# Four stage changes of a graph-convolution and expert kernel rebuilt: row pairs inside edge batches, early reads, weights split ahead, no output scratch

### Which function is being tuned?

```python
# x [6250, 256]; 200000 edges sorted by dst; 8 experts, top 2
def gcn_conv(x, src, dst, ew, W, b):
    deg = segment_sum(ew, dst, N)
    dis = where(deg > 0, rsqrt(maximum(deg, 1e-12)), 0)
    norm = dis[src] * ew * dis[dst]
    return segment_sum(norm[:, None] * (x @ W)[src], dst, N) + b
def gnn(x):                       # with a self loop of weight 1 per node
    h = relu(gcn_conv(x, ..., W1, b1))          # 256 -> 64
    z = relu(gcn_conv(h, ..., W2, b2))          # 64 -> 32
    return sigmoid(relu(z @ Wd1 + bd1) @ Wd2 + bd2)
def ffn(x):                       # D = 256, F = 1024
    shared = gelu(x @ W1s + b1s) @ W2s + b2s
    rw = softmax(x @ Wr); topw, topi = top_k(rw, 2); topw /= sum(topw)
    priv = einsum(gelu(einsum(x, W1p) + b1p), W2p) + b2p
    return shared + einsum(priv, mask of topw)
x = x + gnn(layernorm(x))
x = x + ffn(layernorm(x))
```

### What does the change do?

First stage: 7 row pairs are projected ahead of the batches and 6 inside them, in an order of tiles that frees the middle of the buffer first; moments of 12 tiles are taken earlier, node degrees in the last batch. Dense stage: the second tile's store waits until the missed edges' messages are in; adjacency tile 0 is read back at the end of the stage. Merged stage: the missed edges' records are read before the tiles; the counts of rows per expert, the down weights of experts 0 and 1 and the first tail rows are handled within the last pair; the sums are stored to the output. Routed stage: weights are split two experts ahead, at the end of an expert; the row split no longer waits for the last add, the marks do; units are added to the output with a bounds check, and the copy at the end is gone.

```diff
-    acc_dram = nc.dram_tensor("result_sums", (NP + UT, D), f32).ap()
...
-        pairs_of = [range(k, min(k + 2, NB)) for k in range(0, NB, 2)]
+        WIDE0, WIDE1 = (at_g - at_z) // (D * 4) // 2 * 2, -(-(at_dis_end - at_z) // (D * 4)) // 2 * 2
+        WIDE1 += 2 * ((WIDE1 * D * 4) < at_dis_end - at_z)
+        order = [*range(WIDE0, WIDE1), *range(WIDE0), *range(WIDE1, NB)]
+        pairs_of = [order[k:k + 2] for k in range(0, NB, 2)]
         NPAIR = len(pairs_of)
-        PRE = 12
+        FIRST, PRE = 7, 13
+        assert all(b == a + 1 for a, b in pairs_of[:-1]) and WIDE0 + 2 * PRE <= WIDE1
+
+        def turn_bank(k):
+            return 0 if FIRST <= k < PRE else 4 + (k - (k >= PRE) * PRE) % 2
+
+        def product_bank(k):
+            return 1 if FIRST <= k < PRE else 6 + (k - (k >= PRE) * PRE) % 2
...
-            xpart = [(0, 12), (12, 24), (24, 36), (36, XA), (XA, NB)]
+            xpart = [(WIDE0, WIDE0 + 6), (WIDE0 + 6, WIDE0 + 14), (WIDE0 + 14, WIDE1), (0, WIDE0), (WIDE1, XA), (XA, NB)]
...
-            moments = [(12 + 6 * k, 18 + 6 * k) for k in range(5)] + [(XA, NB)]
-            assert len(moments) + 2 == NBATCH and 2 * PRE <= 24
+            moments = [order[12 + 6 * k:18 + 6 * k] for k in range(5)] + [order[42:]]
+            assert len(moments) + 2 == NBATCH and PRE - FIRST <= len(moments) and 2 * FIRST <= 14
...
+                    k = FIRST + b - 1
+                    if FIRST <= k < PRE:
+                        act.wait_ge(s_pp, k + 1)
+                        keep_raw(act, k).then_inc(s_pk, 1)
...
+                    k = FIRST + b
+                    if k < PRE:
+                        act.wait_ge(s_pt, k + 1)
+                        copy_turned(act, k).then_inc(s_pc, 1)
...
+                moments_of(order[0:12])
...
-                row_pairs(0, 3)
+                row_pairs(0, 2)
...
-                row_pairs(7, PRE + 1)
-                pe.wait_ge(s_pk, PRE)
+                row_pairs(3, FIRST + 1)
+                pe.wait_ge(s_pk, FIRST)
...
+                        if a == 1 and b == NBATCH - 1:
+                            pe.wait_ge(s_pk, PRE)
+                            pe.wait_ge(s_wp, NBATCH)
+                            for h in range(2):
+                                for q in range(2):
+                                    last = pe.matmul(bank[1][:, P + h * CB:P + (h + 1) * CB], S[:, 2 * q + h, :], cdeg[:, q, :], start=(q == 0), stop=(q == 1))
+                            last.then_inc(s_degn, 1)
+                    k = FIRST + b
+                    if k < PRE:
+                        pe.wait_ge(s_pc, k + 1)
+                        if k > FIRST:
+                            pe.wait_ge(s_pk, k)
+                        project(pe, k).then_inc(s_pp, 1)
...
+                    pool.wait_ge(s_stored, 16)
...
+                pool.wait_ge(s_t, ZONED - PRE)
                 pool.memset(missed1[:, :, :], 0.0).then_inc(s_clear, 1)
-                pool.wait_ge(s_st1, 16)
                 pool.wait_ge(s_trip, 1)
-                m1.gather(pool)
+                m1.gather(pool, s_st1)
...
+                tile_out(0)
+                sp.wait_ge(m1.s_msg, 16)
+                for t in range(1, NB):
                     tile_out(t)
-                for k in range(3):
+                assert (NB - 3) % 3 == 1
+                sp.wait_ge(s_st[1], 16 * len(range(1, NB, 3)))
+                sp.wait_ge(s_sp, NB - 2)
+                sp.dma_start(A[1][:, :, :].rearrange("p h d -> p (h d)"), adj_dram[0]).then_inc(s_tile0, 16)
+                for k in (0, 2):
...
+        s_zr0 = sem("first_tail_zeroed")
+        s_acc = [sem(f"sums_stored{k}") for k in range(XRING)]
+        mid = Region(at_t, at_t_end)
+        w2r = mid.tile("w2_parts", [P, 2, 2, KF, D], f32r)
...
+                    if n == 2:
+                        sp.dma_start(out[v * UT:v * UT + n * P, :].rearrange("(h p) d -> p h d", p=P), x1[:, v % XRING, 0:n, :]).then_inc(s_acc[v % XRING], 16)
+                    else:
+                        sp.dma_start(out[v * UT:N, :], x1[0:N - v * UT, v % XRING, 0, :]).then_inc(s_acc[v % XRING], 16)
...
-                adjacency(0)
+                m2.load(sp)
+                sp.wait_ge(s_st2, 16)
+                adjacency(1)
                 sp.dma_start(raws[0][0][:, :, :], w1s.rearrange("(k p) f -> p k f", p=P)).then_inc(s_raw, 16)
                 sp.dma_start(raws[0][1][:, :, :], w2s.rearrange("(k p) d -> p k d", p=P)).then_inc(s_raw, 16)
-                adjacency(1)
                 rows_in(0)
-                sp.wait_ge(s_st2, 16)
-                m2.load(sp)
...
+                        if v2 == NU - 1:
+                            pe.wait_ge(s_both, NU + 1)
+                            pe.matmul(tot_ps, ones[:, :], accb[:, 1 - (NU - 1) % 2, 0, :], start=True, stop=True).then_inc(s_tot, 1)
                         if v2 == 0:
                             pe.wait_ge(s_low, 2)
-                        sh.up(pe, v2, w1, wide(v2))
-                pe.wait_ge(s_both, NU + 1)
-                pe.matmul(lg_ps[:, 0:NE], ones[:, :], accb[:, 1, 0, :], start=True, stop=True).then_inc(s_tot, 1)
+                        sh.up(pe, v2, w1)
...
+                        if v2 == NU - 1:
+                            act.wait_ge(s_sp, 2 * NB)
+                            for e in range(2):
+                                act.wait_ge(s_rin[e], 32)
+                                act.activation(w2r[:, e, UPPER, :, :], raws[e][1][:, :, :], ACT.Copy).then_inc(s_w2u, 1)
...
+                def lower_part(q):
+                    f = slice(q * KQ, (q + 1) * KQ)
+                    for e in range(2):
+                        v.wait_ge(s_w2u, e + 1)
+                        v.tensor_tensor(w2r[:, e, LOWER, f, :], raws[e][1][:, f, :], w2r[:, e, UPPER, f, :].bitcast(f32), ALU.subtract).then_inc(s_w2l, 1)
+
+                def close_counts():
+                    v.wait_ge(s_tot, 1)
...
+                pool.wait_ge(s_tail, 1)
+                for h in range(2):
+                    pool.indirect_dma_start(out=x_dram, out_offset=bass.IndirectOffsetOnAxis(ap=zidx[:, h, 0:1], axis=0),
+                                            in_=zrow[:, h, :], in_offset=None).then_inc(s_zr0, 16)
+                pool.wait_ge(s_zr0, 32)
...
-                for e in range(NE):
+                for e in range(1, NE):
...
-                        pool.wait_ge(s_low[(e + 1) % 2], 2 * ((e + 1) // 2 + 1))
+                        pool.wait_ge(s_low[e % 2], 2 * (e // 2 + 1))
...
-                        pool.wait_ge(s_ys, u + 1)
+                        pool.wait_ge(s_ys, u + 2)
                         pool.sem_inc(s_mark, 1)
                         for h in range(2):
-                            pool.indirect_dma_start(out=acc_dram, out_offset=bass.IndirectOffsetOnAxis(ap=meta[:, h, 0:1].bitcast(u32), axis=0),
-                                                    in_=ysb[:, h, :], in_offset=None, compute_op=ALU.add).then_inc(s_st, 16)
+                            pool.indirect_dma_start(out=out, out_offset=bass.IndirectOffsetOnAxis(ap=meta[:, h, 0:1].bitcast(u32), axis=0),
+                                                    in_=ysb[:, h, :], in_offset=None, bounds_check=N - 1, oob_is_err=False, compute_op=ALU.add).then_inc(s_st, 16)
...
-                whole = N // P
-                sp.dma_start(out[0:whole * P, :].rearrange("(p r) d -> p (r d)", p=P), acc_dram[0:whole * P, :].rearrange("(p r) d -> p (r d)", p=P)).then_inc(s_out, 16)
-                sp.dma_start(out[whole * P:N, :], acc_dram[whole * P:N, :]).then_inc(s_out, 16)
-                sp.wait_ge(s_out, 32)
...
-                    pe.wait_ge(s_low[s], 2 * (e // 2 + 1))
+                    pe.wait_ge(s_low[s], 2 * (e // 2) + (2 if e < 2 else 1))
                     with nc.tensor.Fori(first, end) as u:
                         un.up(pe, u, w1[:, s, :, :, :])
                         transposes(u + 1)
+                        pe.wait_ge(s_low[s], 2 * (e // 2) + 2)
                         un.down(pe, u, w2[:, s, :, :, :])
...
+                def weighted(u):
+
+                    act.wait_ge(un.s_yd, u + 1)
+                    act.wait_ge(s_w, u + 1)
+                    for h in range(2):
+                        last = act.activation(ysb[:, h, :], ysum[:, h, :], ACT.Copy, scale=wcur[:, h:h + 1])
+                    last.then_inc(s_ys, 1)
+                for e in range(2):
+                    upper(e)
+                    act.sem_inc(s_up[e], 1)
                 first = 0
                 for e in range(NE):
                     end = expert_end(act, e)
-                    if e + 1 < NE:
-                        upper(e + 1, first if e >= 1 else None)
                     with nc.scalar.Fori(first, end) as u:
+                        weighted(u)
                         un.gelu(act, u, e)
-                        act.wait_ge(un.s_yd, u + 2)
-                        act.wait_ge(s_w, u + 1)
-                        for h in range(2):
```

(57 more changed lines are left out.)

151 lines of the change are left out of this document (78 added, 73 removed).

### What did one profiled run look like?

One profiled execution on the slowest core, in us unless ns is written; L12 is line 12 of the kernel. 1 busy time (PEld: TensorE's weight loads), 2 busy tenths in 40 slices (PEclk: granted clock), 3 DMA queues, 4 the chain that ended last, 5 costly groups with the idle time before them and its releaser, 6 DMA issues. The chain is left out here.

```text
span 2152.4 us, 59474 instructions
## 1 busy us (share of the span) xinstructions
PE 1952.0 (91%) x25367; PEld 1864.6 (87%) x25367; DVE 1346.4 (63%) x2693; ACT 1016.7 (47%) x1910; POOL 365.6 (17%) x326
## 2 busy tenths in 40 slices
PE   6488999999999992899999999878999999999994
PEld 6388999999999992799999999878999999999994
DVE  6888999999999971444444444444444544444442
ACT  3764555555555540343343343335555555554542
POOL 3200000000000000121221221215222333332221
PEclk9599999999999996999999999978999999999997
DMA  7264555555555557999888888414233333232225
GB/s 249 61 233 182 233 234 240 234 241 241 241 241 241 241 241 257 409 408 342 323 329 338 328 328 327 158 33 116 44 70 59 81 86 78 47 81 47 42 47 139
DMA packets 108554, 423.57 MB, mean 197 GB/s; under 512 B 23498, under 2 KB 80346, under 8 KB 89310
## 3 DMA queue, kind: packets, MB, share of 16 engines
q1 hardware_dynamic: 74509, 370.40, 44.5%
q0 software_dynamic: 26432, 47.57, 10.2%
q10 hardware_dynamic: 7408, 2.58, 0.5%
HBM read 222.52 MB, written 204.38 MB: 198 GB/s over the span
## 5 line engine op out<-in xcount | busy, mean ns | idle before, releaser
L850 ACT ACTIVATE adj<-psum,evict_scale 128x784 f32<-128x784 f32 x392 | 338.1, 912 | 307.2 <-PE psum L899 306.0
L764 DVE TENSOR_TENSOR key_weight<-eq_high,weights 128x3136 f16<-128x3136 f16 x196 | 349.6, 1783 | 0.1
L899 PE MATMUL psum<-key_weight,eq_low 128*128 128x98 f16 x6272 | 341.6, 211 | 7.2 <-DVE key_weight L764 7.2
L899 PEld LDWEIGHTS psum<-key_weight,eq_low 128*128 128x128 f16 x6272 | 314.6, 98 | 36.2 <-issue 24.0
L1051 PE MATMUL psum<-w_parts,h_parts_routed 128*128 128x256 f32 x2544 | 322.4, 287 | 15.6 <-DVE h_parts_routed L1069 15.6
L1051 PEld LDWEIGHTS psum<-w_parts,h_parts_routed 128*128 128x128 f32 x2544 | 312.6, 194 | 17.0 <-DVE h_parts_routed L1069 17.0
L1040 PE MATMUL psum<-x_parts_routed,w_parts 128*128 128x256 f32 x2544 | 317.5, 285 | 3.3 <-DVE x_parts_routed L1696 3.3
L1040 PEld LDWEIGHTS psum<-x_parts_routed,w_parts 128*128 128x128 f32 x2544 | 312.5, 194 | 3.9 <-DVE x_parts_routed L1696 3.9
L929 PE MATMUL psum<-adj,g 128*64 128x128 f32 x4802 | 313.6, 276 | 0.2 <-issue 0.2
L929 PEld LDWEIGHTS psum<-adj,g 128*64 128x64 f32 x4802 | 278.5, 137 | 6.5 <-issue 0.3
L1069 DVE TENSOR_TENSOR h_parts_routed<-gelu_out_routed,h_parts_routed 128x512 fp32r<-128x512 f32 x212 | 146.3, 693 | 219.5 <-ACT h_parts_routed L1063 219.4
(11 more groups left out here) (287 smaller groups left out, 1906.2 us busy)
## 6 DMA issues: line engine op xcount, KB each, us to landing
adjacency<-adj SPq DMA_DIRECT2D x49, 3136.0 KB, 10.7
adj<-adjacency SPq DMA_DIRECT2D x49, 1600.0 KB, 10.2
adj<-adjacency SPq DMA_DIRECT2D x49, 1536.0 KB, 7.2
xin<-expert_rows SPq DMA_DIRECT2D x54, 260.0 KB, 2.6
x<-in_x_dram SPq DMA_DIRECT2D x24, 256.0 KB, 10.5
result_sums<-x SPq DMA_DIRECT2D x24, 256.0 KB, 3.1
raw_up<-in_L_ffn_W1p_dram POOLq DMA_DIRECT2D x6, 1024.0 KB, 5.4
raw_down<-in_L_ffn_W2p_dram POOLq DMA_DIRECT2D x6, 1024.0 KB, 8.2
```

The lines of the kernel that those rows point to most:

```text
L764: v.tensor_tensor(KW[b][:, :, :, :, :], eqhi[b][:, :, :, :].unsqueeze(1).broadcast_to([P, 4, g8, NB, 2]), w, ALU.mult).then_inc(s_key, 1)
L850: act.activation(o, sums_of.rearrange("p b (k h) -> p h b k", h=NB), ACT.Copy, scale=evs[:, :]).then_inc(s_ev, 1)
L899: last = pe.matmul(o, eqlo[b][:, q, :, r], KW[b][:, 2 * w:2 * w + 2, q, :, r], start=(w == 0), stop=(w == 1))
```

### How fast was the old version?

| | us |
|---|---|
| median of 3 runs | 2158.62 |
| the profiled execution itself | 2154.11 |
| its span | 2152.4 |
| TensorE busy | 1952.0 (91%) |
| VectorE busy | 1346.4 (63%) |
| ScalarE busy | 1016.7 (47%) |
| GpSimd busy | 365.6 (17%) |

### Did it help?

Run time went down by 3.3%.

The changed kernel took 2084.43 us (median of four runs, 2083.73 to 2086.3) against 2156.64 us before (four runs, 2151.49 to 2159.0): a ratio of 0.9669, 95% interval 0.9648 to 0.9691. The forecast was 2078 us, range 2053 to 2102. The executions that were profiled took 2154.11 and 2084.59 us, with spans of 2152.4 and 2082.9 us, so 69.5 us are to be accounted for.

A forecast was written before the change was run, and what follows sets the result against it. Each of four stages is paced by a nearly full engine, so the loss sits at the seams. Gains of 21.5 + 21 + 8 + 10 + 11 + 9 = 80.5 us give 2078 us, range 2053 to 2102.

The forecast's parts named there:

- 8.56 us row read: Routed stage: one expert change also waits through this read of rows, which still meets the raw weight loads.
- splitting two experts ahead: Routed stage, expert changes: down products wait while next weights are split; of about 16 us over six changes, 10 return.
- The copy at the end: End of kernel: the output copy starts only after the last add; sums kept in the output save about 21.5 us.
- The feared cost of adds with a bounds check: Slower case: bounded adds cost 2 us per unit beyond the slack, 106 us over 53 units, 2184 us; chance of slower 0.03.
- The seam between the two adjacency layers: Merged stage: TensorE's second layer waits 17.38 us for edge messages; earlier tile 0 and edge records put tile 3 21 us earlier.
- The seam between the merged and the routed stage: First routed matmul starts 15 us after the merged stage's last; count arithmetic, half a weight split and tail rows leave: 8 us.
- The start: First stage: seven row pairs ahead bring ScalarE's first edge batch near 43 us, 9 us; earlier degrees and fewer pairs, 2.
- The first layer's messages: The 9.1 us wait for the first layer's messages goes, as the stores no longer crowd it: 9 us.

### Why the forecast of a gain of 80.5 us came out as 69.5

**The main cause was under-sized.** The largest part of the gain, 27.0 us, came from the routed stage, and most of that from the order in which ScalarE works when one expert's units end and the next one's begin. A unit there is up products on TensorE, an activation on ScalarE, the lower part of the activated values on VectorE, and down products on TensorE. Before, ScalarE weighted the last unit's result, split both pieces of the next weights (3.6 us) and only then activated the up products that were ready. VectorE waited for the first of these pieces, took the lower parts of both, and only then that of the activated values, which ended the wait of the down products: 15.6 us in six waits (total us, times, longest us).

```profile
PE psum L1051 <- DVE h_parts_routed L1069: 15.6, 6, 2.6
```

The change puts ScalarE's first piece beneath the last unit's down products, so that VectorE can begin 2.9 us sooner. With ScalarE's old order put back alone the kernel took 2104.87 us instead of 2084.43, the stage was 22.7 us longer, and the six waits were back with 15.1 us; the other 7.6 us were products that ran longer.

The forecast saw the place (down products 8.8 us apart where 6.2 are needed, six times about 16 us) but gave 10 us, because it held back for an 8.56 us row read. That step was a misreading: the piece is a read's whole flight on the chain, and TensorE waited only 1.12 us for it, in the kernel before:

```profile
1744.23 0.66 PE L1643 MATMUL psum<-ident,xin 128*128 128x128 f32 x4 [1.12 <-DMA xin<-expert_rows]
```

Nor did the forecast price what a pause costs afterwards: behind three of the six pauses the down products took 7.43 to 7.51 us before the change, behind the other three 6.01 or 6.02. It also named "splitting two experts ahead" as the means. The kernel before split the weights at the same place, between two experts, into the pair of buffers just left; what is new is that both pieces go ahead of the last unit's weighting, the first of them beneath that unit's down products. The run with the old order still split two experts ahead, and lost the gain.

**The row split freed from the add** was not priced. VectorE no longer waits for a unit's last add before it splits the next rows. With that wait put back alone the kernel took 2095.3 us and the stage was 8.95 us longer: with the new order the last add of an expert is issued later, and the next row read follows it. It is a companion of the new order; each is worth more beside the other, so the two costs are not to be added.

**The copy at the end** was forecast at 21.5 us and was worth 16.8. The mechanism was right, the size was not: the DRAIN instruction with which GpSimd closes the stage, 4.68 us long, ran beneath the copy and is now the end of the span. With scratch and copy put back the kernel took 2101.37 us, 16.9 more. The feared cost of adds with a bounds check, which was to make 2184 us, did not show: the stage took 639.8 us with plain adds and 639.7 with bounded ones.

**The seam between the two adjacency layers** was forecast at 21 us and kept 15.0. The first tile's product of the edges that the windows missed came 19 us earlier within the stage, so the reading was right to about 2 us; what failed is that all of it was put into the sum. Some 4 us went back while transfers set the pace (in the 55 us from the merged stage's start the DMA engines' busy share was full, at 364 GB/s, and TensorE waited 8.6 us in six waits for tiles). With only the edge records moved back the kernel took 2089.41 us, with only tile 0 moved back 2094.59; in the traces that is 6.6 and 7.6 us of the 15.0.

**The seam between the merged and the routed stage** was forecast at 8 us and gave 2.3. The step that failed was to take the count arithmetic for what held the barrier. In the trace before, VectorE ended its arithmetic at 1447.85 us, and GpSimd's closing DRAIN, 8.16 us long from 1439.7, ended in the same 0.1 us. Taking one of two that end together returns nothing. After the change VectorE is done by 1419.4 and every engine waits for GpSimd until 1425.8. Counted from the last tile's missed-edge product the barrier even opened 0.9 us later than before (70.5 us against 69.6); the gain lies behind it. It is the zeroing of the first tail rows: done in the routed stage again, it put the first routed product 3.1 us later and the time at 2087.38 us. The Trainium skill, Perfetto Trace Analysis, "Sequencer-only Instruction (DRAIN, etc)", says that a DRAIN's span in a profile begins when its semaphores are satisfied, so that the span is its execution and not a wait for them. The trace agrees as far as it shows: the piece begins 0.2 us after the branch ahead of it, and kept 8.2 to 8.3 us with and without the tail rows.

**The start** was forecast at 11 us and gave 2.6. The step that seven row pairs ahead, instead of twelve, bring ScalarE to the first batch of edge windows near 43 us was right (41.86 us), but it took the batch's start for its worth. VectorE then waits 7.7 us for node features whose read is issued only at 36.92 us, behind the edge records, so its weights of the second batch come 6.0 us earlier and not 11.3. The batches, now with a row pair inside, give 3.4 of that back: the four full ones take 7.2 us each instead of 6.85, and ahead of the seventh VectorE waits 3.6 us for ScalarE instead of 1.3. No run took these apart, so how the shortfall divides is a reading of the traces.

**The first layer's messages** were forecast at 9 us and gave 5.7: TensorE's wait fell from 9.1 to 2.0 us, and VectorE's behind it from 10.7 to 3.4. Why less than the wait's own 7.1 arrived later was not tried.

So the total came within 11 us by luck: one term 17 us too small stood against five that were together 28 us too large.

### What carries over to other kernels?

Before you price the removal of what ends last at a barrier, list what every engine does until it and how near the second comes: here GpSimd's closing DRAINs of 8.3 and 4.7 us took over where arithmetic and a copy were taken away. Where two engines hand work over in a loop, follow the wait back through every engine of the chain and look at what in-order work stands in front of the awaited item on each; an order that puts one 1.9 us piece of ScalarE beneath 5.76 us of TensorE's other work was worth 22.7 us here, more than any transfer moved. Of two early reads that serve the same first product, move both: here one alone gave about half.

### What did the runs show of the hardware that was not expected?

- GpSimd's closing DRAIN took 8.16 to 8.32 us at the end of the merged stage in four kernels and 4.68 us at the end of the program in three, while those of VectorE and ScalarE there took at most 0.94 us. It is no constant: at the ends of the first and the dense stage it took 18.7 and 6.6 us before the change and 20.2 and 13.1 after it, beneath other engines' work, where it cost nothing. What sets its length was not tried.
- Behind pauses of 2.5 us, with TensorE busy up to them, 48 down products took 7.50 us in one place and 6.02 us in another. In the slow place the granted clock was 1.00 before the pause and until 1852.5 us, 0.50 from 1853.0 to 1856.0, and 1.00 again from 1856.5, a mean of 0.77 over the products; behind the three pauses of the kernel before after which they took 6.01 or 6.02 us the mean was 1.00. The Trainium skill, TensorE: Matmul & The Clock Gate, "Part 1: The HAM clock gate (the "warmup" mystery)", says that the granted clock takes one of two levels, 1.2 and 2.4 GHz; the trace agrees, with 0.50 and 1.00 and other shares only in the two windows in which it switched (0.71 and 0.87). Why one pause brought the lower level and another of the same length did not was not tried.
- An indirect add with a bounds check took as long as one without: 1.67 us of GpSimd per half of a unit on average in the changed kernel, 1.66 with plain adds put back, and the same length of stage.
